# Attention kernel on one core: transposes ahead of the value products, normalise ahead of t_h, reciprocal ahead of the output pass

## The edit

On TensorE, transposes(i) is issued ahead of values(i+1) instead of behind it. On ScalarE, normalise(i) is issued ahead of t_high(i+1). On VectorE, denominator(i) is issued ahead of output(i-1) and v_low(i), and for batch 0 p1_columns() ahead of v_low(0). No operation is added or removed.

```diff
--- before.py
+++ after.py
@@ -325,13 +325,13 @@
                     if i >= 1:
                         pe.wait_ge(o_done, i)
                     rows_of_x1(i + 2)
-                if i + 1 < B:
-                    pe.wait_ge(vl_done, i + 1)
-                    values(i + 1)
                 pe.wait_ge(a_done, i + 1)
                 if i == 0:
                     pe.wait_ge(prep_sb["rowT"], 1)
                 transposes(i)
+                if i + 1 < B:
+                    pe.wait_ge(vl_done, i + 1)
+                    values(i + 1)
             pe.wait_ge(vl_done, B)
             pe.wait_ge(al_done, B)
             mix(B - 1)
@@ -414,11 +414,11 @@
                 if i == 0:
                     act.wait_ge(prep_sb["sums"], 1)
                     activation(a1_exp[:], a1_diff[:], ACT.Exp).then_inc(prep_sb["a1_exp"], 1)
-                if i + 1 < B:
-                    t_high(i + 1)
                 if i == 0:
                     act.wait_ge(prep_sb["p1_columns"], 1)
                 normalise(i)
+                if i + 1 < B:
+                    t_high(i + 1)
                 if i + 2 < B:
                     x1_high(i + 2)
             a_high(B - 1)
@@ -552,12 +552,12 @@
                 exponent_bias(i)
                 if i == 0:
                     heads_and_rows()
+                denominator(i)
+                if i == 0:
+                    p1_columns()
                 else:
                     output(i - 1)
                 v_low(i)
-                denominator(i)
-                if i == 0:
-                    p1_columns()
                 if i + 1 < B:
                     t_low(i + 1)
             a_low(B - 1)
```

## What the kernel has to compute

```python
# layer 0: x1 = x + x @ W_e + (gelu(cond @ W_proj + b_proj) @ W_u)     (the last term: one row per batch)
# layer 1, with X2 = x1 and X1 = cond broadcast over the rows:
X = jnp.concatenate([X1e, X2], axis=-1)
A1 = jnp.einsum('bqd,bkd->bqk', X1e @ Wq1 + bq1, X1e @ Wk1 + bk1) * s
A2 = jnp.einsum('bqd,bkd->bqk', X2 @ Wq2 + bq2, X2 @ Wk2 + bk2) * s
A = softmax(A2) - alpha * softmax(A1)
out = x1 + jnp.einsum('bqk,bkd->bqd', A, X @ Wv + bv)
```

## Where the time went without the edit

| | before |
|---|---|
| median of 3 runs | 284.53 us (281.81 to 285.78) |
| profiled execution: time / span | 281.31 us / 279.2 us |
| TensorE matmul busy | 265.1 us (95%) |
| VectorE busy | 172.5 us (62%) |
| ScalarE busy | 154.0 us (55%) |
| GpSimd busy | 84.4 us (30%) |
| share of TensorE in the chain that ended last | 91% |
| mean granted TensorE clock | 0.98 |

### Its profile

The page is one execution under the profiler, slowest core; times in us unless marked ns, Lnnn a source line. Parts: engine busy times, 40 slices in busy tenths (PEclk is TensorE's granted clock), DMA queues, the critical chain, the costliest instruction groups (busy, mean ns, idle before and its releaser), DMA issues.

```text
span 279.2 us, 5401 instructions
## 1 busy us (share of the span) xinstructions
PE 265.1 (95%) x2122; PEld 257.2 (92%) x2122; DVE 172.5 (62%) x411; ACT 154.0 (55%) x396; POOL 84.4 (30%) x74
## 2 busy tenths in 40 slices
PE   6997999999999999999999999999999999999944
PEld 5897999999999999999999999999999999999833
DVE  1368666666666666666666666666666666666652
ACT  2535456566565556566565555565565565665540
POOL 2953033240423333240433333240433333120000
PEclk9999799999999999999999999999999999999995
DMA  7800012222221112222221122222221122201000
GB/s 244 287 2 0 23 57 75 77 75 77 75 73 54 41 62 76 79 75 78 76 72 48 39 71 75 77 76 77 76 73 47 35 75 75 77 38 41 38 38 38
DMA packets 10968, 19.51 MB, mean 70 GB/s; under 512 B 1600, under 2 KB 1600, under 8 KB 10944
## 3 DMA queue, kind: packets, MB, share of 16 engines
q1 hardware_dynamic: 9936, 18.09, 19.9%
q10 hardware_dynamic: 1008, 1.09, 1.1%
HBM read 10.79 MB, written 8.39 MB: 69 GB/s over the span
## 4 chain that ended last, share of the span: by engine, by line
PE 91%; DVE 4%; DMA 2%; issue 1%; ACT 1%; ACTq 0%; DVEq 0%
PE o_ps L203 35%; PE s_ps L203 17%; PE v_ps L203 16%; PE t_ps L203 15%; PE at_ps L250 5%; DMA wq2T_in<-in_wq_columns 2%; PE at_ps L197 1%; DVE o_sb L474 1%; PE v_ps L277 1%; DVE v_l L446 1%; DVE cT L537 1%; DVE rowT L540 0%; ACT a_nat L397 0%; DVE x_l L433 0%; ACT x_h L370 0%
## 5 line engine op out<-in xcount | busy, mean ns | idle before, releaser
L183 POOL TENSOR_TENSOR x_h<-x_col,zeros 128x512 fp32r<-128x512 f32 x32 | 42.0, 1312 | 158.3 <-DMA x_col<-in_x_columns 151.4
L390 ACT ACTIVATE e_nat<-s_ps,exp_bias 128x256 f32<-128x256 f32 x64 | 29.8, 470 | 54.8 <-DVE exp_bias L463 54.8
L433 DVE SCALAR_TENSOR_TENSOR x_l<-o_ps,rT,x_h 128x256 fp32r<-128x256 f32 x64 | 28.0, 479 | 25.5 <-ACT x_h L370 25.5
L440 DVE SCALAR_TENSOR_TENSOR t_l<-t_ps,h0T,t_h 128x256 fp32r<-128x256 f32 x64 | 28.0, 479 | 23.4 <-ACT t_h L376 23.4
L185 POOL TENSOR_TENSOR x_l<-x_col,x_h 128x512 fp32r<-128x512 f32 x32 | 41.2, 1286 | 2.5
L376 ACT ACTIVATE t_h<-t_ps,h0T 128x256 fp32r<-128x256 f32 x64 | 26.8, 470 | 26.6 <-PE t_ps L203 26.6
L474 DVE TENSOR_SCALAR o_sb<-o_ps,rowT 128x256 f32<-128x256 f32 x64 | 28.1, 480 | 18.4 <-PE o_ps L203 18.4
L397 ACT ACTIVATE a_nat<-e_nat,neg_alpha_p,r_den 128x256 f32<-128x256 f32 x64 | 34.8, 595 | 1.5 <-DVE r_den L467 1.0
L450 DVE TENSOR_TENSOR a_l<-at_ps,a_h 128x512 fp32r<-128x512 f32 x32 | 22.1, 692 | 17.3 <-ACT a_h L385 17.3
L385 ACT CAST a_h<-at_ps 128x512 fp32r<-128x512 f32 x32 | 18.8, 586 | 25.0 <-PE at_ps L250 25.0
L203 PE MATMUL o_ps<-a_h,v_h 128*128 128x256 f32 x128 | 29.0, 309 | 3.5 <-DVE a_l L450 1.5
(11 more groups left out here) (87 smaller groups left out, 570.4 us busy)
## 6 DMA issues: line engine op xcount, KB each, us to landing
x_col<-in_x_columns SPq DMA_DIRECT2D x32, 256.0 KB, 4.2
out<-o_sb SPq DMA_DIRECT2D x32, 256.0 KB, 2.0
wv_in<-in_wv_rows SPq DMA_DIRECT2D x2, 256.0 KB, 6.4
wk2T_in<-in_wk_columns SPq DMA_DIRECT2D x1, 257.0 KB, 4.1
wp_in<-in_wp_rows ACTq DMA_DIRECT2D x1, 256.0 KB, 3.9
we_in<-in_we_rows SPq DMA_DIRECT2D x1, 256.0 KB, 3.7
wq2T_in<-in_wq_columns ACTq DMA_DIRECT2D x1, 256.0 KB, 5.1
wu_in<-in_wu_rows ACTq DMA_DIRECT2D x1, 256.0 KB, 6.3
```

The lines of the kernel that those rows point to most:

```text
L183: nc.gpsimd.tensor_tensor(x_h[:, j % 2], x_col[:, j % NX], zeros[:], ALU.add).then_inc(xh_done, 1)
L390: last = activation(e_nat[:, s, :], s_ps[:, s, :], ACT.Exp, bias=exp_bias[:, s:s + 1], accum_out=den[:, s:s + 1])
L433: last = stt(out=x1_l[:, i % 2, t, :], in0=o_ps[:, i % NP, t, :], scalar=rT[:, t, i:i + 1], in1=x1_h[:, i % 2, t, :].bitcast(F32), op0=ALU ...
L440: last = stt(out=t_l[:, e, :], in0=t_ps[:, e, :], scalar=h0T[:, e:e + 1], in1=t_h[:, e, :].bitcast(F32), op0=ALU.add, op1=ALU.subtract)
```

## Measured

The kernel now needs 6.3% more time.

The changed kernel takes 302.43 us (median of four executions, 300.3 to 306.04) against 284.01 us (median of four); ratio 1.0628, 95% interval 1.0518 to 1.0737. The measured time lies in the predicted range (300.5 us, 293 to 305).

What follows compares the result with a forecast made beforehand. TensorE was taken to bound the steady state; about 15.5 us from 29 late o_ps releases, plus 1.5 us in batch 0, less 0.75 us at the end, gave +16 us on 284.5: 300.5 us, range 293 to 305.

Steps and rivals of the forecast that it cites:

- the mechanism, its place and its count: VectorE's output pass, behind a reciprocal waiting for exponentials, frees o_ps late; TensorE's product waits in 29 batches, about 15.5 us.
- the granted clock as 9 tenths: TensorE's clock stays at 9 tenths after the start; if new short gaps lowered it, the time would be longer still.
- the size of a batch's delay: On TensorE, the o_ps product's end moves from 145.71 to about 146.26: 0.55 us a batch.
- The handoff from the output pass to the product: From VectorE to TensorE: o_ps comes free near 144.50 and the product starts near 144.56.
- what the freed wait for a_l is worth: In steady state TensorE has no wait to remove; an earlier a_l returns only 0.07 us of issue time a batch.
- the case in which the o_ps buffer is free in time: VectorE frees o_ps before TensorE drains queries(i+1): no gap, 3 us given back, 281.5 us; within 2% had chance 0.06.
- The ends: Batch 0: values(1) no longer fills the wait for rowT, 1.5 us more; last batch: ScalarE's reciprocal wait saves 0.75 us.
- the a_l step: In steady state on TensorE, an earlier a_l was held to return only 0.07 us of issue time a batch.

## Looking back

### Why the prediction was right, and where its terms were off

**The main cause.** The reciprocal was put ahead of the output pass on VectorE. It waits for the exponentials; the output pass, which could have run, waits behind it, and the third o_ps buffer, an accumulator in PSUM, comes free too late for the next product. TensorE waits for it 29 times, 0.68 us on average. With the whole change the kernel takes 302.43 us against 284.01 before; with the output pass alone put back in front it took 276.79 us; with VectorE's new order alone, and nothing else of the change, it took 306.53 us. With the reciprocal between the halves of the output pass it took 291.92 us: releasing the buffer 0.42 us earlier gave back 0.42 us a batch.

**Right: the mechanism, its place and its count.** The prediction said that VectorE's new order delays the release of o_ps, that the delay returns in 29 batches, and that the chain behind it is fixed. The trace shows the wait 29 times, and the period went from 7.87 to 8.49 us. The prediction read the granted clock as 9 tenths and said that the time would be longer if the new gaps lowered it. A 9 on the page stands for 90% or more: the clock was 1.00 from 50 to 262 us in both kernels, so the clock is no part of the loss there.

The Trainium skill, on the page "Perfetto Trace Analysis", section "Optimization Strategy", says that the same gap repeating on the engine that should be saturated can mean that there isn't room in SBUF or PSUM for the next tile. The sign is here, 0.68 us 29 times in front of a PSUM buffer; but the number of buffers was the same in every run, and the gap went away with an order in which the buffer is read sooner.

**Off: the size of a batch's delay.** It was put at 0.55 us and measured 0.63 us (17.5 / 28). The handoff from the output pass to the product was taken as 0.06 us, without a row behind it; on this path it is 0.14 us in every batch. The product behind the wait took 1.66 us where 1.72 was assumed. Two sums were also off: a product that starts at 144.56 and takes 1.72 us ends at 146.28 and not at 146.26, and 29 times 0.55 us is 16.0 us and not 15.5. The values and scores behind the product took 0.03 us more than before (1.46 and 1.44 against 1.45 and 1.42). Measured, 28 periods cost 17.5 us.

**Off: what the freed wait for a_l is worth.** The prediction said that the steady state held no wait of TensorE for the new order to remove. It gave 0.07 us of issue time a batch as what an earlier a_l (the low part of the attention weights, which VectorE writes) could return, and 281.5 us for the case in which the o_ps buffer is free in time. This step failed. In the kernel before, TensorE waited for a_l ahead of the mix product (attention weights times values) in each batch, and the loss showed as a longer product (1.67 us for 12 matmuls that take 1.41 when streamed) beside 0.06 us of waiting, so it is 0.3 us a batch and not 0.07. Transposes and normalise moved forward make a_l ready in time, and the product then takes 1.41 us. With the output pass in front and batch 0 in its old order the kernel took 274.36 us, ratio to before 0.9628 (0.9551 to 0.9704), at 7.57 us a batch. The forecast total did not suffer from this, since with the late buffer TensorE only reaches its wait 0.3 us earlier: the loop over the exponentials sets the period either way. That is seen in the two waits for the output pass at one period of 8.5 us: 0.68 us with the whole change, 0.38 us with VectorE's order alone.

The Trainium skill, on the page "Perfetto Trace Analysis", section "Tensor Engine Instruction (MATMUL, LD_WEIGHTS)", says that the profiler estimates the end of a TensorE instruction, so that its time "is a model, not a measurement". No run here can show the true end. What the traces show is that the first two matmuls behind a wait stand with 0.47 or 0.48 us where streamed ones have 0.40, and that the product as a whole shows the loss.

**The parts of the change, apart.** Moving transposes and normalise forward alone took 281.15 us, ratio 0.9913 (0.9866 to 0.9961), 7.71 us a batch. With the reciprocal ahead of v_low too, but behind the output pass, it is 7.57. With the reciprocal ahead of the output pass it is 8.49. So the change gives 0.3 us a batch and takes 0.9.

**The ends.** For batch 0, 1.5 us were forecast, since the values product no longer fills the wait for rowT; the stretch to the first product of batch 3 grew by 1.9 us, which holds the first late buffer too, so 1.3 us (1.9 - 0.63) are of batch 0. With TensorE's and ScalarE's parts alone, where no buffer is late, the same stretch grew by 1.1 us (7.84 against 6.73). At the end 0.75 us less were forecast and 0.3 came; the transposes of batch 30 now wait for normalise as well as those of batch 31 (two waits, 3.2 us together, where there was one of 2.8).

The profiled execution of the changed kernel also lost 1.9 us before any moved operation ran, which the prediction has no term for: one early product took 3.22 us in it and 2.00 in the kernel before. Of the eight kernels profiled it took 2.00 us in the two whose VectorE order is that of before, and 3.04 to 3.59 us in the six others, among them the two fastest. So it is not the late buffer; whether it goes with the kernel or with the execution is open, with one trace of each.

**Luck in the number.** The total was forecast as 16 us more and the medians differ by 18.4, the profiled executions by 21.0. The nearness owes something to chance: the a_l step missed by 0.2 us a batch without harm, and the 1.9 us at the start were partly offset by comparing with a median 2.7 us above the profiled execution.

**Still open.** No run took the o_ps wait away by a fourth buffer with the reciprocal left in front.

### What to carry to other kernels

On an engine that works through one order, put an operation that has yet to wait behind the one whose input is ready and whose output frees a buffer: here 0.17 us of reciprocal in front of 0.88 us of output pass cost 26 us (302.43 against 276.79, or 0.92 us in each of 28 periods). Price such a swap as a path, from what starts the wait to the product that needs the buffer; if that path is longer than the work that covers it, and the next batch's path starts from the product it delayed, the difference comes back every batch. And look for a saturated engine's losses in the length of its groups too: a product that takes 1.67 us where its like take 1.41 is a wait that the idle times hardly show.

### What the runs showed of the hardware

The handoff from VectorE to TensorE came in two sizes on the chains of these traces: 0.04 us from t_l to the scores and from v_l to the values, where one wait stands in front of the product, and 0.14 us from o_sb, a_l and rowT, where the program has two waits in front of it. Whether the second wait is the cause was not tested apart. From ScalarE to the transposes, with one wait, it was 0.04 us.

Gaps of 0.68 us every 8.5 us did not lower TensorE's clock: the granted clock was 1.00 (2.4 GHz) from 50 to 262 us of the changed kernel. One profiled execution without any gap in its batches, that with the output pass alone put back, had 0.95 in that stretch and 1.50 us for 12 matmuls; the later one with the same steady order had 1.00 and 1.41. What lowered it is not known.
